# Six output tiles of a graph convolution's second product by Strassen's algorithm, in pairs, with the transposed part moved first

### What is the reference?

```python
def adjacent_mat(adj):
    adj = adj + jnp.eye(adj.shape[0], dtype=adj.dtype)
    deg = jnp.sum(adj, axis=1)
    dinv = jnp.where(deg > 0, deg ** (-0.5), 0.0).astype(adj.dtype)
    return dinv[:, None] * adj * dinv[None, :]
A_c = jax.lax.stop_gradient(A)                      # A = Coefficient2 = adj
adj = adjacent_mat((A_c + A_c.T) * 0.5)
y = Coefficient2 @ adj
y = y @ x
# outside:
x = _layernorm(x + y, axis=-1)
```

### Which lines change?

The output tiles 1 and 2, 3 and 4, 5 and 6 form pairs. A pair is a product of a 2 x 2 block matrix (two tiles by two halves of five blocks each) with the 2 x 2 blocks of U (the same halves by two halves of 256 columns). Seven block products P1 to P7, of five blocks of 128 and 256 columns, replace the eight (the Winograd form of Strassen's algorithm). GpSimd forms the sums S1 to S4 of the `adjt` blocks for each pair; GpSimd (three blocks of each half) and VectorE (two) form the sums T1 to T4 of U once. The products are combined on VectorE from PSUM, with GpSimd adding the residual in the chain; ScalarE copies P1 out of PSUM and does the normalisation of these tiles. The short block is added with the plain rule, in four tails of 256 columns. Tiles 0 and 7 stay as they were. The transposed part (8, 9, T) comes first, then tile 0, the pairs, and tile 7. Core of the diff:

```diff
--- before.py
+++ after.py
...
-    OUTS = [0, 1, 2, 3, 8, 9, T, 4, 5, 6, 7]
-    EARLY = 4
+    LAST = G1 - 1
+    OUTS = [8, 9, T, 0, 1, 2, 3, 4, 5, 6, LAST]
+    PAIRS = [(1, 2), (3, 4), (5, 6)]
+    ALONE = 4
     KY = 2
     NY = FULL // KY
     FT = D // P
+    NP7 = 7
+    P1, P6, P2, P5, P7, P3, P4 = range(NP7)
+    READS = 8
     U_BANK = (0, 1, 2, 3)
-    U_TURNED = {T: 4, 8: 5, 9: 6}
-    TILE_BANK = (7, 0, 1, 2, 7, 3, 4)
-    Y_BANK = (3, 4, 5, 6)
+    U_TURNED = {T: 0, 8: 1, 9: 2}
+    Y_BANK = (4, 5, 6, 7)
     Y_TURNED = {8: 0, 9: 1, T: 2}
-    LAST = OUTS[-1]
+    FIRST_BANK = 3
+    PAIR_BANK = ({P1: 4, P6: 5, P5: 6, P7: 7, P3: 3}, {P1: 0, P6: 1, P5: 2, P7: 5, P3: 6},
+                 {P1: 7, P6: 3, P5: 4, P7: 0, P3: 1})
     LAST_WIDE = 7
-    LAST_BANK = (5, 6, 7)
+    LAST_BANK = (2, 5, 6)
+    NB = 4
...
+    def unit_y(j):
+        return j
     def unit(i, h):
-        return 2 * i + h + (NY if i >= EARLY else 0)
-    def unit_y(j):
-        return 2 * EARLY + j
+        return (NY if i == 0 else NY + 2 + NP7 * len(PAIRS)) + h
+    def unit_p(q, i):
+        return NY + 2 + NP7 * q + i
+    def product_of(n):
+        q, i = divmod(n - unit_p(0, 0), NP7)
+        return (q, i) if 0 <= q < len(PAIRS) else None
+    def read(q, c):
+        return READS * q + ("U2", "C11", "U4", "U3", "C22", "C12", "C22 tail", "C21").index(c) + 1
+    def ended(q, c):
+        return 4 * q + ("C11", "C12", "C22 tail", "C21").index(c) + 1
...
+                pool.wait_ge(p2_acc, FT)
+                pool.wait_ge(u_lo_done, G1)
+                nc.gpsimd.tensor_tensor(t3, b(True, 0, 1), b(False, 0, 1), ALU.add).then_inc(ta_done, 1)
+                nc.gpsimd.tensor_tensor(t2, b(True, 1, 1), b(False, 1, 1), ALU.add).then_inc(ta_done, 1)
+                pool.wait_ge(ta_done, 1)
+                nc.gpsimd.tensor_tensor(t1, t3, b(True, 0, 0), ALU.subtract).then_inc(ta_done, 1)
+                pool.wait_ge(ta_done, 3)
+                nc.gpsimd.tensor_tensor(t1, t1, b(False, 0, 0), ALU.subtract).then_inc(ta_done, 1)
+                nc.gpsimd.tensor_tensor(t3, t2, t3, ALU.subtract).then_inc(ta_done, 1)
+                pool.wait_ge(ta_done, 5)
+                nc.gpsimd.tensor_tensor(t2, t2, t1, ALU.subtract).then_inc(ta_done, 1)
+                pool.wait_ge(ta_done, 6)
+                nc.gpsimd.tensor_tensor(t4, b(True, 1, 0), t2, ALU.subtract).then_inc(ta_done, 1)
+                pool.wait_ge(ta_done, 7)
+                nc.gpsimd.tensor_tensor(t4, t4, b(False, 1, 0), ALU.add).then_inc(ta_done, 1)
...
+            def s123(q):
+                if q == 0:
+                    pool.wait_ge(w2_lo_done, FULL)
+                    pool.wait_ge(u_turned, 3)
+                else:
+                    pool.wait_ge(h_lo_done, unit_p(q - 1, P5) + 1)
+                nc.gpsimd.tensor_tensor(s1_tiles(q), a_tiles(q, 1, 0), a_tiles(q, 1, 1), ALU.add).then_inc(a_sums, 1)
+                pool.wait_ge(a_sums, 4 * q + 1)
+                nc.gpsimd.tensor_tensor(s2_tiles(q), s1_tiles(q), a_tiles(q, 0, 0),
+                                        ALU.subtract).then_inc(a_sums, 1)
+                nc.gpsimd.tensor_tensor(a_tiles(q, 1, 0), a_tiles(q, 0, 0), a_tiles(q, 1, 0),
+                                        ALU.subtract).then_inc(a_sums, 1)
+            def s4(q):
+                pool.wait_ge(h_lo_done, unit_p(q, P1) + 1)
+                pool.wait_ge(a_sums, 4 * q + 3)
+                nc.gpsimd.tensor_tensor(a_tiles(q, 0, 0), a_tiles(q, 0, 1), s2_tiles(q),
+                                        ALU.subtract).then_inc(a_sums, 1)
+            def add_x(q, r, c, part):
+                j = position(PAIRS[q][r])
+                pool.wait_ge(res_here[j % NX], res_landed(j))
+                nc.gpsimd.tensor_tensor(pair_xs(q, r, c), part, pair_xs(q, r, c), ALU.add).then_inc(x_added, 1)
+            t_sums()
+            s123(0)
+            t_low(3, 3)
+            t_low(4, 4)
+            s4(0)
+            for j in range(ALONE):
+                inverse_std(j)
+            for q in range(len(PAIRS)):
+                pool.wait_ge(p1_read, q + 1)
+                add_x(q, 0, 0, p1_copy())
+                pool.wait_ge(pair_read, read(q, "U2"))
+                add_x(q, 1, 0, u2_sum())
+                if q > 0:
+                    inverse_std(position(PAIRS[q - 1][1]))
+                pool.wait_ge(pair_read, read(q, "U4"))
+                add_x(q, 0, 1, u4_sum())
+                add_x(q, 1, 1, u4_sum())
+                if q + 1 < len(PAIRS):
+                    s123(q + 1)
+                    s4(q + 1)
+                inverse_std(position(PAIRS[q][0]))
+            inverse_std(position(PAIRS[-1][1]))
+            inverse_std(position(LAST))
...
-            if 0 <= j < NY:
-                return AT[:, j * KY:(j + 1) * KY, SW:N]
-            i, h = divmod(n if j < 0 else n - NY, 2)
+            if n < NY:
+                return AT[:, n * KY:(n + 1) * KY, SW:N]
+            if product_of(n):
+                q, i = product_of(n)
+                return {P1: a_tiles(q, 0, 0), P2: a_tiles(q, 0, 1), P3: a_tiles(q, 0, 0), P4: a_tiles(q, 1, 1),
+                        P5: s1_tiles(q), P6: s2_tiles(q), P7: a_tiles(q, 1, 0)}[i]
+            i, h = (0, n - unit(0, 0)) if n < unit_p(0, 0) else (LAST, n - unit(LAST, 0))
             return AT[:, h * KH:(h + 1) * KH, i * P:(i + 1) * P]
...
             def at_high(n):
                 wait_unit(act, n)
+                if product_of(n):
+                    q, i = product_of(n)
+                    if i in (P5, P6, P7, P3):
+                        act.wait_ge(a_sums, 4 * q + (P5, P6, P7, P3).index(i) + 1)
...
+            normalise(1)
+            for q in range(len(PAIRS)):
+                n = unit_p(q, 0)
+                act.wait_ge(h_done, unit_p(q, P1) + 1)
+                if q > 0:
+                    act.wait_ge(pair_read, read(q - 1, "U2"))
+                    act.wait_ge(x_added, 4 * (q - 1) + 1)
+                nc.scalar.activation(p1_copy(), pair_bank(q, P1), ACT.Copy).then_inc(p1_read, 1)
+                at_high(n + 4)
+                if q == 0:
+                    normalise(2)
+                at_high(n + 5)
+                normalise(position(PAIRS[q - 1][1]) if q else position(0))
+                for i in range(6, 11):
+                    if n + i <= unit(LAST, 1):
+                        at_high(n + i)
+                normalise(position(PAIRS[q][0]))
+            normalise(position(PAIRS[-1][1]))
...
+            for q, (i1, i2) in enumerate(PAIRS):
+                j1, j2 = position(i1), position(i2)
+                e1, e2 = j1 % NX, j2 % NX
+                def at_next(i):
+                    if unit_p(q, 0) + i <= unit(LAST, 1):
+                        at_low(unit_p(q, 0) + i)
+                at_next(4)
+                dve.wait_ge(p1_read, q + 1)
+                dve.wait_ge(h_done, unit_p(q, P6) + 1)
+                if q > 0:
+                    dve.wait_ge(x_added, 4 * (q - 1) + 2)
+                nc.vector.tensor_tensor(u2_sum(), pair_bank(q, P6), p1_copy(), ALU.add).then_inc(pair_read, 1)
+                at_next(5)
+                shift_of(j1 - 1)
+                dve.wait_ge(x_added, 4 * q + 1)
+                dve.wait_ge(pair_end, ended(q, "C11"))
+                nc.vector.tensor_tensor(pair_xs(q, 0, 0), pair_bank(q, P2), pair_xs(q, 0, 0),
+                                        ALU.add).then_inc(pair_read, 1)
+                at_next(6)
+                if q > 0:
+                    dve.wait_ge(x_added, 4 * q)
+                dve.wait_ge(pair_read, read(q, "U2"))
+                dve.wait_ge(h_done, unit_p(q, P5) + 1)
+                nc.vector.tensor_tensor(u4_sum(), pair_bank(q, P5), u2_sum(), ALU.add).then_inc(pair_read, 1)
+                at_next(7)
+                dve.wait_ge(x_added, 4 * q + 2)
+                dve.wait_ge(h_done, unit_p(q, P7) + 1)
+                nc.vector.tensor_tensor(pair_xs(q, 1, 0), pair_bank(q, P7), pair_xs(q, 1, 0),
+                                        ALU.add).then_inc(pair_read, 1)
+                dve.wait_ge(x_added, 4 * q + 4)
+                nc.vector.tensor_tensor(pair_xs(q, 1, 1), pair_bank(q, P7), pair_xs(q, 1, 1),
+                                        ALU.add).then_inc(pair_read, 1)
+                at_next(8)
+                dve.wait_ge(pair_end, ended(q, "C12"))
+                nc.vector.tensor_tensor(pair_xs(q, 0, 1), pair_bank(q, P3), pair_xs(q, 0, 1),
+                                        ALU.add).then_inc(pair_read, 1)
+                dve.wait_ge(pair_read, read(q, "C22"))
+                dve.wait_ge(pair_end, ended(q, "C22 tail"))
+                nc.vector.tensor_tensor(pair_xs(q, 1, 1), pair_bank(q, P6), pair_xs(q, 1, 1),
+                                        ALU.add).then_inc(pair_read, 1)
+                at_next(9)
+                dve.wait_ge(pair_read, read(q, "C12"))
```

(266 more changed lines are left out.)

81 lines of the change are left out of this document (29 added, 52 removed).

### What does the profiler show before the change?

How to read it: one execution, slowest core, us unless ns; L and a number is a source line. 1 busy time by engine, 2 the same in 40 slices (tenths; PEclk the granted TensorE clock), 3 DMA queues, 4 the chain that set the end, 5 groups by cost and what they waited for, 6 DMA issues and landing times.

```text
span 171.6 us, 2295 instructions
## 1 busy us (share of the span) xinstructions
PE 165.3 (96%) x848; PEld 144.7 (84%) x848; DVE 106.0 (62%) x206; ACT 53.1 (31%) x76; POOL 23.6 (14%) x42
## 2 busy tenths in 40 slices
PE   6999999999999999999999999999999999999990
PEld 6978788888888888999988888889999988888880
DVE  6797997978998239275146168555312347777542
ACT  2144444425442239183137122111122311110002
POOL 2212442433441000000000011010100001211101
PEclk9999999999999999999999999999999999999997
DMA  5999999999973700004002003311110001341111
GB/s 169 396 411 417 407 410 407 412 244 313 411 193 88 267 0 2 0 4 93 0 0 52 22 2 120 120 65 65 66 56 0 0 4 61 124 122 61 61 65 61
DMA packets 9131, 24.77 MB, mean 144 GB/s; under 512 B 1158, under 2 KB 1542, under 8 KB 9120
## 3 DMA queue, kind: packets, MB, share of 16 engines
q1 hardware_dynamic: 8688, 24.01, 39.6%
q10 hardware_dynamic: 432, 0.61, 1.1%
HBM read 20.32 MB, written 2.88 MB: 135 GB/s over the span
## 4 chain that ended last, share of the span: by engine, by line
PE 87%; DMA 6%; SPq 3%; DVE 2%; issue 1%; ACT 0%; DVEq 0%; ACTq 0%
PE bank L749 12%; PE bank L751 12%; PE bank L750 12%; PE bank L818 9%; PE bank L809 7%; PE bank L813 7%; PE bank L762 7%; PE bank L761 7%; PE bank L760 7%; DMA AT<-in_adjt 6%; PE bank L756 2%; PE bank L755 2%; PE bank L772 2%; SPq L288 1%; DVE w_lo L599 1%
## 5 line engine op out<-in xcount | busy, mean ns | idle before, releaser
L474 ACT ACTIVATE w_hi<-AT 128x640 fp32r<-128x640 f32 (+1 forms) x21 | 15.5, 742 | 42.8 <-PE bank L751 30.9
L749 PE MATMUL bank<-u_hi,w_hi 128*128 128x512 f32 (+1 forms) x65 | 25.3, 389 | 0.0
L751 PE MATMUL bank<-u_hi,w_lo 128*128 128x512 f32 (+1 forms) x65 | 25.1, 386 | 0.0
L750 PE MATMUL bank<-u_lo,w_hi 128*128 128x512 f32 (+1 forms) x65 | 25.1, 386 | 0.0
L620 DVE TENSOR_TENSOR w_lo<-AT,w_hi 128x640 fp32r<-128x640 f32 (+1 forms) x21 | 17.2, 823 | 10.2 <-ACT w_hi L474 10.1
L389 POOL TENSOR_TENSOR rstd<-mv,mhalf 128x1 f32<-128x1 f32 x11 | 6.0, 550 | 109.8 <-DVE mv L640 109.8
L809 PE MATMUL bank<-v_hi,w_hi 128*128 128x512 f32 x72 | 17.9, 391 | 0.2 <-DVE w_hi L582 0.2
L818 PE MATMUL bank<-v_hi,w_lo 128*128 128x512 f32 x72 | 17.9, 391 | 0.1
L813 PE MATMUL bank<-v_lo,w_hi 128*128 128x512 f32 x72 | 17.8, 389 | 0.0
L818 PEld LDWEIGHTS bank<-v_hi,w_lo 128*128 128x128 f32 x72 | 13.4, 188 | 3.2 <-DVE w_lo L599 0.5
L809 PEld LDWEIGHTS bank<-v_hi,w_hi 128*128 128x128 f32 x72 | 13.5, 188 | 3.2 <-issue 0.4
(11 more groups left out here) (90 smaller groups left out, 290.7 us busy)
## 6 DMA issues: line engine op xcount, KB each, us to landing
AT<-in_adjt SPq DMA_DIRECT2D x9, 677.0 KB, 16.4
xs<-in_x SPq DMA_DIRECT2D x21, 256.0 KB, 4.3
ring_early<-in_adj SPq DMA_DIRECT2D x7, 677.0 KB, 16.9
out<-xs SPq DMA_DIRECT2D x11, 256.0 KB, 2.0
ring_own<-in_adj SPq DMA_DIRECT2D x2, 677.0 KB, 11.6
AT<-in_adjt ACTq DMA_DIRECT2D x2, 256.0 KB, 4.5
ring_own<-in_adj SPq DMA_DIRECT2D x2, 256.0 KB, 4.2
t_hi<-t_hi SPq DMA_DIRECT2D x2, 253.9 KB
```

The lines of the kernel that those rows point to most:

```text
L474: nc.scalar.activation(at_part(w_hi, n), at_source(n), ACT.Copy).then_inc(h_hi_done, 1)
L749: nc.tensor.matmul(dst, hi, v_high, start=first, stop=False)
L750: nc.tensor.matmul(dst, hi, v_low, start=False, stop=False)
L751: return nc.tensor.matmul(dst, lo, v_high, start=False, stop=last)
```

### What were the times without the change?

| what | value |
|---|---|
| time, median of 3 runs | 173.3 us (173.14 to 173.32) |
| the profiled execution: its own time | 173.49 us |
| its span in the profile | 171.6 us |
| granted clock, mean | 0.995 |
| TensorE (PE) busy | 165.3 us, 96% |
| VectorE (DVE) busy | 106.0 us, 62% |
| ScalarE (ACT) busy | 53.1 us, 31% |
| GpSimd (POOL) busy | 23.6 us, 14% |

### What was expected?

TensorE was taken as the bound: 173.3 us less 2.9 us for three pairs gives 170.4 us, and 0.7 us of waits makes 171.1 us, range 170.1 to 175.0 us.

### Did it help?

Slower: a run takes 13.6% more time than it did.

| | before | after |
|---|---|---|
| time, median | 173.28 us | 196.9 us (196.55 to 197.22) |
| ratio | | 1.1359, 95% interval 1.1336 to 1.1381 |
| the profiled execution: its own time, its span | 173.49 us, 171.6 us | 196.55 us, 194.8 us |
| granted clock, mean | 0.995 | 0.956 |

The kernel is 23.6 us slower; 171.1 us was forecast. Ratios leave out executions more than 1.5% above the fastest of the same kernel. The first part of the page after: busy time, share of the span and instructions.

A forecast was written before the change was run, and what follows sets the result against it.

The forecast's parts named there:

- What bounds the kernel where the change acts: From 84 to 164 us TensorE never idles at full clock; VectorE has slack, 6.32 of 8 us in its busiest stretch.
- TensorE's own sum: In the pairs, 113 steps of 0.120 us replace 64 of 0.227 us: 0.97 us less per pair, 2.9 us for three.
- VectorE's load for a pair: Per pair, seven splits of 0.82 us and eight PSUM additions of 0.42 us, 9.1 us plus statistics, fit tightly in 13.6 us.
- GpSimd's chain from pair to pair: Four sums take 6 to 9 us; next pair's first-product copy is on time or up to 4 us late; 0.7 us counted.
- The strongest case for slower: GpSimd's sums take 2.3 us or more; third product of pairs two and three waits 3 us each: 176.4 us; slower overall 0.30.
- The transposed part first: Putting the transposed part ahead of the pairs removes no matmul; nothing was counted for it.

### Why was the prediction wrong?

**The main cause.** The prediction had a small gain, 171.1 us for 173.3; measured were 196.9 us. The operand sums that Strassen's scheme needs cost 24.7 us: with all of them left out the kernel took 172.2 us. The sums of U, the result of the first product (T1 to T4), are 13.4 us of it (183.5 us without them), and the sums of the `adjt` blocks the other 11.3 us; without the sums of U, TensorE still waited 9.6 us within the pairs.

The 13.4 us come from GpSimd's share of the sums of U alone: with its eight additions and two splits (a split is the subtraction that gives a low remainder) left out, while VectorE kept all of its own, the kernel took 183.6 us, as fast as without any sums of U. GpSimd's instructions make VectorE slow: an addition of 512 elements with both inputs in SBUF takes VectorE 0.68 us alone and 2.2 us beside GpSimd, a split of 640 elements 0.82 us alone and up to 3.5 us beside it. From the first of its additions for U to the copies that TensorE waits for, VectorE needed 27.5 us without any idle time, and 13.5 us for the same instructions with GpSimd's share left out. The Trainium skill, "SBUF — State Buffer", section "SBUF: two separate sides", says that VectorE and GpSimd share one pair of ports under an exclusive lock for a whole instruction, taken by a VectorE instruction with two SBUF inputs only against a GpSimd one that reads SBUF. By that rule, the traces agree: VectorE's additions that take one input from PSUM stayed at 0.42 us beside GpSimd's sums. One place does not fit a lock that goes to whoever starts first: a GpSimd addition listed from 93.85 us on took 4.45 us, while VectorE ran three additions with both inputs in SBUF at 0.68 us each; what decides the order stays open.

**What bounds the kernel where the change acts.** Said to be TensorE, with slack on VectorE, 6.32 of 8 us in its busiest stretch (another had 6.39, which changes nothing). That was true of the kernel before and was carried over to the kernel after. There VectorE was busy from 88 to 120 us without a gap, and TensorE waited 7.9 us for two copies out of PSUM that stood behind the sums in VectorE's queue.

**TensorE's own sum.** 2.9 us less for three pairs, from a step of 0.227 us for 512 columns and of 0.120 us for 256. Mechanism and steps were right: with all sums left out the kernel was 1.1 us faster than before (172.23 for 173.35 us, ratio 0.992 to 0.995) and still had waits of 0.9 us. The remaining 0.9 us was not located.

**The step that failed: the sums of U.** The prediction had no term for them at all. They are 16 additions and four splits on VectorE and GpSimd, and four copies on ScalarE, and they stand between the first product and the first pair, ahead of the splits and copies that TensorE waits for. Put at nothing, they turned out to be on the path: the first pair started at 130.4 us, 14 us after it would have without a wait (in the kernel without any sums it started at 116.2 us, and TensorE had no wait ahead of it).

**VectorE's load for a pair.** Forecast: seven splits of 0.82 us and eight additions of 0.42 us fit into 13.6 us. As a load on VectorE once the pairs run this was right: the additions from PSUM took 0.42 us, and within the pairs most splits took 0.82 us, those beside GpSimd's sums 1.3 to 1.5 us. But before the first pair, beside GpSimd, they took 2.2 to 3.5 us, because 0.82 us came from a profile in which GpSimd was nearly idle. The trace before had a warning, among the rows that the prediction itself used: GpSimd's additions of 128 elements took 0.46 us at best and 1.13 us in the median beside VectorE. It was read as a cost for GpSimd only, not as one that VectorE pays as well.

**GpSimd's chain from pair to pair.** Forecast: 1.5 to 2.3 us for a sum of 640 elements, and the copy of the first product on time or up to 4 us late, of which 0.7 us in all were counted. The sums took 1.6 to 2.0 us and the copy was 3.1 us late, twice. So the size was right and the share that was counted was wrong: with a chain that ends between 0 and 4 us late at two places, 0.7 us was near the best case. The sums were not the slow link: four took 6.9 us, near the low end of the 6 to 9 us forecast, but 3.4 us more passed until the copy, in which GpSimd waited 1.77 us for the variance, gave the reciprocal deviation, and ScalarE normalised a tile. Moving the copy ahead of the normalisation took only 1.6 us off: the wait went to the next link, a split that needs GpSimd's sums, and pair three still followed pair two after 19.5 us instead of 13.6. With the sums started earlier as well, this fell to 16.5 us and the time to 192.6 us.

**The clock.** It had no term either. Behind the waits of 2.2, 7.9, 3.1 and 3.1 us TensorE ran at 1.2 GHz for a while in this kernel (granted clock 0.50, 0.21 us for a step of 256 columns), 7.7 us in all on top of 18.0 us of waits. The strongest case for slower, 176.4 us, had the waits of the copy right (3 us each), but from sums of 2.3 us or more, which took 1.6 to 2.0 us: the number came by luck. It had neither the clock nor the sums of U.

**The transposed part first** was forecast to cost and bring nothing, and does: with all sums left out TensorE has no wait in it.

### What carries over to other kernels?

Where TensorE is the bound and another engine prepares its operands, a scheme that trades matmuls for additions must be costed on the engines that add: here 2.9 us of TensorE were bought with 61 us more of GpSimd and 38 us more of VectorE (busy time, in which what they slow each other down by is counted). Give every added stage a term of its own, and ask for each where the first consumer stands in the queue behind it. Durations of VectorE with two SBUF inputs, read from a profile where GpSimd is idle, do not hold beside GpSimd; look for rows where both are busy, and add to the waits that follow what the clock takes (7.7 us for 18.0 us here).

### What did the runs show of the hardware?

Additions of VectorE with both inputs in SBUF and those of GpSimd take turns: 0.68 us became 2.2 us for 512 elements, and one GpSimd addition of 768 elements stretched to 4.45 us (1.85 us for the first one, with no VectorE instruction of that kind started before it) while VectorE did three in a row. Additions with one input from PSUM were not affected (0.42 us beside GpSimd's sum).

The lower clock does not follow every wait of some 3 us: with the sums of U left out, the granted clock behind one of 3.1 us stayed at 1.00, where behind one of 3.1 us in the changed kernel it was 0.50.
